# Three groups of edges a pass in place of four, in the count loop of a graph convolution

## What was changed

`EG` is the number of groups in a pass, of the buffers `hot` and of their two lists of semaphores. The number of groups for which the arrays are laid out, `ET`, is rounded up to a multiple of it and goes from 160 to 159.

```diff
 TAIL = N - (NT - 1) * P
-EG = 4
+EG = 3
 GE = -(-EDGES // (EG * P))
 ET = EG * GE
 LAST = -(-EDGES // P)
```

## What the kernel has to compute

```python
def _gcn_conv(x, row, col, W, b, n_nodes):
    h = x @ W
    deg = segment_sum(ones(col.shape[0]), col, num_segments=n_nodes)
    dis = where(deg > 0, rsqrt(deg), 0.0)
    norm = dis[row] * dis[col]
    msg = h[row] * norm[:, None]
    out = segment_sum(msg, col, num_segments=n_nodes)
    return out + b

# dst is about 1250 * u ** 2 with u uniform, and the edges are sorted by dst
edge_index = stack([src, dst])                 # self loops are appended
x = x + gnn(layernorm(x), edge_index, W1, b1, W2, b2)      # conv, relu, conv
x = x + ffn(layernorm(x), router_w, router_b, fc1_w, fc1_b, fc2_w, fc2_b)
# ffn: top 2 of 8 experts, silu(h1) * h2, width 512 -> 2 * 1024 -> 512
```

## Where the time went without the edit

| what | value |
|---|---|
| device time, median of 3 runs | 759.71 us (756.62 to 759.88) |
| the profiled execution | 756.51 us, span 754.5 us |
| PE busy (TensorE's matmuls) | 695.9 us, 92% |
| DVE busy (VectorE) | 479.9 us, 64% |
| ACT busy (ScalarE) | 269.7 us, 36% |
| POOL busy (GpSimd) | 101.1 us, 13% |
| PE's share of the chain that ended last | 80% |

### Its profile

How to read it: one execution, slowest core, us unless ns; L and a number is a source line. 1 busy time by engine, 2 the same in 40 slices (tenths; PEclk the granted TensorE clock), 3 DMA queues, 4 the chain that set the end, 5 groups by cost and what they waited for, 6 DMA issues and landing times.

```text
span 754.5 us, 10813 instructions
## 1 busy us (share of the span) xinstructions
PE 695.9 (92%) x3571; PEld 537.8 (71%) x3571; DVE 479.9 (64%) x959; ACT 269.7 (36%) x381; POOL 101.1 (13%) x83
## 2 busy tenths in 40 slices
PE   3876999999999992899999999999999999999993
PEld 1533545588988882678887887887878787888882
DVE  6888769832328687484468377387878685465342
ACT  5475112233320315141154254355554542141221
POOL 3000000000000001121122122122313132121111
PEclk9999999999999995799999999999999999999997
DMA  7000001000009322701571661858494932232111
GB/s 243 1 1 2 0 5 53 1 1 0 1 2 362 140 85 94 278 20 38 191 269 28 239 222 29 290 170 300 160 327 141 335 132 41 69 141 43 28 28 28
DMA packets 22970, 85.66 MB, mean 114 GB/s; under 512 B 4458, under 2 KB 4714, under 8 KB 15760
## 3 DMA queue, kind: packets, MB, share of 16 engines
q1 hardware_dynamic: 17216, 71.62, 25.0%
q0 software_dynamic: 5712, 13.48, 8.9%
HBM read 72.85 MB, written 12.24 MB: 113 GB/s over the span
## 4 chain that ended last, share of the span: by engine, by line
PE 80%; DVE 9%; ACT 5%; issue 4%; DMA 1%; DVEq 0%; POOL 0%; ACTq 0%; SPq 0%; POOLq 0%
PE ps L1348 42%; PE ps L583 8%; PE ps L657 6%; PE ps L622 6%; PE ps L485 5%; PE ps L1328 5%; DVE wlo L1453 5%; PE ps L642 4%; ACT whi L1402 2%; PE ps L467 1%; PE ps L670 1%; DVE ysb L1441 1%; ACT xnT L716 1%; DVE a L1468 1%; ACT apart L706 1%
## 5 line engine op out<-in xcount | busy, mean ns | idle before, releaser
L1348 PE MATMUL ps<-whi,xlo 128*128 128x512 f32 x384 | 106.2, 399 | 0.0
L1348 PE MATMUL ps<-whi,xhi 128*128 128x512 f32 x384 | 104.2, 393 | 0.7 <-ACT xhi L1397 0.7
L1348 PE MATMUL ps<-wlo,xhi 128*128 128x512 f32 x384 | 103.7, 392 | 0.0
L1453 DVE TENSOR_TENSOR wlo<-raw,whi 128x2048 fp32r<-128x2048 f32 x45 | 101.7, 2285 | 2.8 <-ACT whi L1402 2.7
L1410 ACT ACTIVATE ahi<-ps 128x512 fp32r<-128x512 f32 x48 | 28.8, 599 | 167.2 <-PE ps L1328 167.2
L1348 PEld LDWEIGHTS ps<-whi,xhi 128*128 128x128 f32 x384 | 72.6, 189 | 16.7 <-ACT xhi L1397 1.1
L1348 PEld LDWEIGHTS ps<-wlo,xhi 128*128 128x128 f32 x384 | 72.6, 189 | 15.6
L1348 PEld LDWEIGHTS ps<-whi,xlo 128*128 128x128 f32 x384 | 70.9, 190 | 13.9
L1288 POOL DMA_INDIRECT xg<-expert_inputs,next_i x26 | 40.9, 1571 | 275.6 <-DVE next_i L1448 259.4
L1402 ACT ACTIVATE whi<-raw 128x2048 fp32r<-128x2048 f32 x42 | 77.2, 1905 | 0.0
L1009 DVE TENSOR_SCALAR hot<-iota,key 128x640 bf16<-128x640 f16 x208 | 66.5, 382 | 14.9 <-PE ps L583 10.7
(11 more groups left out here) (208 smaller groups left out, 900.2 us busy)
## 6 DMA issues: line engine op xcount, KB each, us to landing
raw<-in_wall SPq DMA_DIRECT2D x48, 1024.0 KB, 5.9
bias<-in_fc1b SPq DMA_DIRECT2D x8, 1024.0 KB, 8.0
xres<-in_x SPq DMA_DIRECT2D x3, 768.0 KB, 6.3
expert_inputs<-xn SPq DMA_DIRECT2D x9, 256.0 KB, 2.1
out<-xres SPq DMA_DIRECT2D x9, 256.0 KB
Wg<-in_W SPq DMA_DIRECT2D x2, 1024.0 KB, 8.0
bias<-in_fc2b SPq DMA_DIRECT2D x8, 256.0 KB, 9.1
xg<-expert_inputs,next_i POOLq DMA_INDIRECT x26, 5.3
```

Source lines behind the costliest of these rows:

```text
L1348: mm = pe.matmul(o, l[:, k, :], w(e, c)[:, k, :], start=start and n == 0, stop=stop and n == len(steps) - 1)
L1453: v.tensor_tensor(wlo_flat(place(e, c)), loaded(e, c), whi_flat(place(e, c)), ALU.subtract)\
```

## Timing with the edit

Change in run time: +0.54%.

| | before | after |
|---|---|---|
| device time, median of 17 runs each | 756.62 us (755.28 to 761.40) | 761.28 us (759.54 to 763.42) |
| ratio, 95% interval | 1 | 1.0054 (1.0043 to 1.0065) |
| the profiled execution, its span | 756.51, 754.5 us | 762.65, 760.8 us |
| multiplications of the count loop, passes | 416, 52 | 378, 63 |

What follows compares the result with a forecast made beforehand. The count loop's passes on TensorE, then the buffer round between VectorE and TensorE, were taken to bound the kernel. 63 x 1.10 = 69.3 against 52 x 1.31 = 68.1 us gave +1.2 us: 760.3 us, range 755.5 to 765.0.

Steps and rivals of the forecast that it cites:

- a buffer's round: Count loop: VectorE and TensorE hand over a one-hot buffer in 1.09 us, hidden under 1.31 with four, exposed with three.
- +1.2 us from the loop: Whole count loop: 63 passes at 1.10 us, 69.3 us, against 52 at 1.31, 68.1 us.
- the length of a pass, 1.10 us: Count loop with three buffers: each three-group pass was claimed to take about 1.10 us.
- The price of block 0: First block of destinations in the count loop: three more passes, a loss of about 1.4 us.
- three of +0.6: Blocks 6 to 8 of the count loop: from two passes to three, about 0.6 us lost each.
- ten of -0.4: Last ten blocks of the count loop: two passes kept, 2.2 us for some 2.6, about 0.4 us gained each.
- TensorE's own turn from pass to pass: Count loop: about 0.22 us of each 1.31 us four-group pass was claimed as TensorE's turn, not its work.
- its rival: Count loop: the turn is mostly hidden, so 18 groups fewer bring 5.8 us; over 0.5% faster had chance 0.13.
- the 1.04 us that TensorE would need with three: Count loop: a three-group pass on TensorE alone, 0.82 us of multiplications plus 0.22 us of turn.
- The way to 754 us: Count loop: a group costs 0.32 us wherever it runs, 18 fewer bring 5.8 us; over 0.5% faster had chance 0.13.
- The way to 767 us: Count loop: the shorter pass exposes more waiting, 1.20 us each; over 0.5% slower had chance 0.17.

## Afterwards

### Why the prediction came out as it did

**The main cause.** The count loop makes a one-hot of each group of edges on VectorE and multiplies it on TensorE. With three one-hot buffers in place of four it runs at the pace at which a buffer goes round between the two engines, 1.11 to 1.22 us a pass, whether a pass holds three groups or two (1.11 us). Two kernels with the same instructions and the same 63 passes of three groups took 763.0 us with three buffers and 747.3 us with six. So the 19 groups that the change saves (416 multiplications to 378) are worth less than the 11 more passes (52 to 63) cost at that pace. Three-group passes with four buffers were not run; how much of the 15.8 us the fourth alone would bring is open.

**What was right.** The prediction named this mechanism: a buffer's round, 0.57 us from TensorE's first multiplication to VectorE's next start and 0.52 us back, is hidden under a four-group pass and takes over with three. With two groups a pass the steps were measured at 0.57 and 0.53, then 0.58 and 0.53 us. It counted 63 passes from the density of the destinations; there are 63. It gave about 0.4 us of gain to each of the ten last blocks of destinations, which keep their passes: together they gained 3.06 us, 0.3 each.

**What was luck.** It put the kernel at 760.3 us, and 761.28 were measured, inside the range. But 760.3 less its +1.2 us from the loop is a before of about 759 us (759.71 was the median of the first three runs), where seventeen runs give 756.62. On that base +1.2 us would have been 757.8 us, 3.5 below the measured time. The base was too high by about as much as the loss was too small.

**What was mis-sized.** The sum forecast +1.2 us, that is, hardly any change, with a kernel within 0.5% as the likeliest case. Measured are +4.1 us, 0.54%, just over that bound, which the interval of 0.43 to 0.65% spans. The term is the length of a pass, 1.10 us: passes inside a block alternate between 1.11 and 1.22, 1.165 on average in block 0 and 1.15 in the late blocks. At 1.155, between the two, 63 passes take 72.8 us against the prediction's 69.3, and against its 68.1 of before that is +4.7. By stages the loss was +4.1 us in a run of the same loop with the arrays laid out for 160 groups as before, whose clock was as before and whose span was 3.7 us longer. The round was summed right and taken as a floor that the pass would touch each time. Every second pass came later. There the chain of waits shows 0.18 us of issue time on TensorE between one pass and the next, while the timeline names VectorE's one-hot as what ended such a gap; which of the two it was, and why just the second pass pays, was not isolated.

The price of block 0 was put at 1.4 us. It was 1.95 in the run with 160 groups, and 2.9 in the profiled one after, where four passes and not two began at the lower clock (granted 0.50), at about 1.6 us each. The blocks that were named (block 0, three of +0.6, ten of -0.4) add up to -0.8 us and not to the +1.2 of the sum. The rest lay in blocks that got no price of their own: blocks 1 to 3 went from 10 passes to 14 and lost 2.95 us, while blocks 4 and 5 gained 1.2. Blocks 6 to 9 lost 0.9 us each and not 0.6, and block 9, which the prediction did not name, went to three passes as well.

**What was wrong.** The prediction read 0.22 us of each four-group pass (1.31 less 8 x 0.137) as TensorE's own turn from pass to pass, and used it for its rival and for the 1.04 us that TensorE would need with three. There is no such turn: with six buffers TensorE went through four passes of three groups in one run of 24 multiplications, 0.136 us each ((3.42 - 0.30) / 23), 0.82 us a pass. The Trainium skill, "TensorE: Matmul & The Clock Gate", section "Wait — 56ns, not 53.3ns?", gives columns over 2.4 GHz and about 2.5 ns for matmuls in a row; an estimate from that for 320 columns is 135.8 ns, and the trace agrees. About half of the 0.22 us was waiting for one-hots: with half as many columns written, 0.30 in place of 0.38 us a one-hot, and the same multiplications, the four-group pass fell from 1.30 to 1.19 us. The 0.10 us a pass that were left over the multiplications were not isolated in the four-group loop. The misread turn did no harm to the forecast only because the round is longer than 1.04. It would have misled anyone who used it to price the loop as it was before: the kernel with three groups a pass and six buffers is 1.5% faster than before, and the prediction had TensorE's turn where this gain lay.

**The rivals.** The way to 754 us (a group costs 0.32 us wherever it runs) fails on the two-group passes, where one costs 0.55. The way to 767 us (1.20 us a pass) had the right sign and went a little too far. The head of the kernel, with arrays for 159 groups and not 160, does not carry the loss: with 160 groups the kernel took 761.02 us, and with 159 groups and two passes written out in the body of the loop the head was as short as before (the loop opened at 66.99 us, before at 66.81).

### What to carry to other kernels

When two engines pass buffers in a ring, add up the round of one buffer from rows of the trace (the consumer's start to the producer's next start, and the producer's start to the consumer's) and compare it with the ring's work; with a margin, since the measured pass was 5% over the round here and not at it. The number of groups in a pass and the number of buffers are two choices: here one constant held both, and cutting the waste of the first cost the second. A gap at each pass boundary may be a wait: change the number of buffers with the instructions kept before it is priced as a turn of the engine. And take the time of before from enough runs, when the forecast change is smaller than their spread.

### What the runs showed of the hardware that was not expected

- VectorE's one-hot of 640 columns took 382 ns and one of 320 columns 302 ns: half of the columns save a fifth of the time.
- Register work counted in this short loop. One remainder and buffer addresses by register in both engines' passes made a pass 1.64 us, with three buffers and with six, where fixed addresses gave 1.11 to 1.22 with three. The two parts were not told apart.
- A condition and a second pass in the loop's body cost hardly anything: with three buffers 763.02 us (ratio to before 1.0064, interval 1.0043 to 1.0085) against 761.28 (1.0054) for the plain loop.
- Six buffers let TensorE go through six passes of three groups without a gap, 36 multiplications in 5.05 us (one-hots written ahead).
- A released buffer reaches VectorE 0.57 us after the first of its two multiplications begins, though at 0.137 us apiece both are through issue after 0.27 us. The Trainium skill, "Perfetto Trace Analysis", section "Tensor Engine Instruction (MATMUL, LD_WEIGHTS)", says that the semaphore goes out after PSUM has acknowledged the writes, and that the end of a matmul in the profile is an estimate; that fits the order of events here, and no run splits the 0.57 us further.
